# Placing the sums, the small products and GpSimd's splits in the slots of an attention kernel

### What does this kernel compute?

```python
def block(x):                      # x: (16, 512, 128)
    e = layernorm(x)
    q, k, v = e @ Wq.T + bq, e @ Wk.T + bk, e @ Wv.T + bv       # 16 heads of 8
    p = softmax(q @ k.T / sqrt(512)) * triu(ones(512, 512))     # mask after softmax
    a = layernorm(e + p @ v) * gamma + beta
    x = x + layernorm(a)
    h = gelu(ternary_linear(layernorm(x), w_up))                # 128 -> 512
    return x + layernorm(ternary_linear(h, w_down))             # 512 -> 128
```

### Which lines change?

- `sum_step` does all three groups of products in the odd slot of each step; before, they were divided between the even and the odd slot, except in steps 0 and 8 of a sequence.
- The small products of TensorE (transposes, projections, down products, the sums of squares) move to even slots, and the instructions of the other engines that go with them.
- GpSimd's six splits move: the three of Q from -66, -64, -62 to -62, -61, -56, the three of K from -61, -60, -59 to -55, -53, -46. The stores that follow move with them.
- VectorE's output instructions move from 94 and 96 to 93 and 94, GpSimd's placing of the values from -23 to -24.

```diff
--- before.py
+++ after.py
@@ -277,10 +277,10 @@
                         rest_of_setup()
                 if due(n, -74) is not None:
                     xn_store(due(n, -74))
-                if due(n, -61) is not None:
-                    parts_out(due(n, -61), 0, Q_PART)
-                if due(n, -58) is not None:
-                    parts_out(due(n, -58), 1, K_PART)
+                if due(n, -55) is not None:
+                    parts_out(due(n, -55), 0, Q_PART)
+                if due(n, -45) is not None:
+                    parts_out(due(n, -45), 1, K_PART)
                 if due(n, -32) is not None:
                     rows_in(due(n, -32))
                 if due(n, -6) is not None:
@@ -291,8 +291,8 @@
                     xn_back(due(n, 8))
                 if due(n, 28) is not None:
                     x_back(due(n, 28))
-                if due(n, 97) is not None:
-                    o_out(due(n, 97))
+                if due(n, 95) is not None:
+                    o_out(due(n, 95))
 
             for n in range(FIRST, LAST):
                 slot(n)
@@ -366,32 +366,29 @@
                                             start=True, stop=True)
                 last.then_inc(sm["up_ready"], 1)
 
-            def sum_step(b, w, half):
+            def sum_step(b, w):
                 quad, kt = w // T, w % T
                 i, g = quad % 2, quad // 2
                 n = (2 * w) % RING
                 first, final = i == 0 and kt == 0, i == 1 and kt == T - 1
-                if half == 0:
-                    if w == 0:
-                        wait(pe, sm["v_copied"], b + 1)
-                    if first:
-                        wait(pe, sm["sumsT_done"], 2 * b + g)
-                    wait(pe, sm["exp_done"], UNITS * b + 2 * w + 2)
+                if w == 0:
+                    wait(pe, sm["v_copied"], b + 1)
+                if first:
+                    wait(pe, sm["sumsT_done"], 2 * b + g)
+                wait(pe, sm["exp_done"], UNITS * b + 2 * w + 2)
+                for j in range(4):
+                    nc.tensor.matmul(sums[32 * j:32 * j + 32, kt * P:], v_one[b % 2][:, kt, i, 8, :],
+                                     probs[n + j // 2][:, j % 2, kt * P:], start=first, stop=False)
+                wait(pe, sm["masked"], UNITS * b + 2 * w + 2)
+                for j in range(4):
+                    last = nc.tensor.matmul(sums[32 * j:32 * j + 32, kt * P:(kt + 1) * P],
+                                            v_only[b % 2][:, kt, i, 4 * g + j, :], diag[n + j // 2][:, j % 2, :],
+                                            start=False, stop=False)
+                if kt:
                     for j in range(4):
-                        nc.tensor.matmul(sums[32 * j:32 * j + 32, kt * P:], v_one[b % 2][:, kt, i, 8, :],
-                                         probs[n + j // 2][:, j % 2, kt * P:], start=first, stop=False)
-                if half == (kt < T - 1):
-                    wait(pe, sm["masked"], UNITS * b + 2 * w + 2)
-                    for j in range(4):
-                        last = nc.tensor.matmul(sums[32 * j:32 * j + 32, kt * P:(kt + 1) * P],
-                                                v_only[b % 2][:, kt, i, 4 * g + j, :], diag[n + j // 2][:, j % 2, :],
-                                                start=False, stop=False)
-                if half == 1:
-                    if kt:
-                        for j in range(4):
-                            last = nc.tensor.matmul(sums[32 * j:32 * j + 32, 0:kt * P], v_one[b % 2][:, kt, i, 4 * g + j, :],
-                                                    probs[n + j // 2][:, j % 2, 0:kt * P], start=False, stop=final)
-                    last.then_inc(sm["summed"], 1)
+                        last = nc.tensor.matmul(sums[32 * j:32 * j + 32, 0:kt * P], v_one[b % 2][:, kt, i, 4 * g + j, :],
+                                                probs[n + j // 2][:, j % 2, 0:kt * P], start=False, stop=final)
+                last.then_inc(sm["summed"], 1)
 
             def transpose4(src, ready):
                 for t in range(T):
@@ -460,32 +457,27 @@
                     max_unit(*max_at(n))
                 if due(n, U1) is not None:
                     up_fill(due(n, U1), 1)
-                if step_at(n):
-                    b, w, half = step_at(n)
-                    if w % (STEPS // 2):
-                        sum_step(b, w, half)
-                    elif half == 1:
-                        sum_step(b, w, 0)
-                        sum_step(b, w, 1)
-                if due(n, -73) is not None:
-                    xn_transpose(due(n, -73))
-                if due(n, -69) is not None:
-                    q_project(due(n, -69))
-                if due(n, -67) is not None:
-                    k_project(due(n, -67))
-                if due(n, -65) is not None:
-                    v_project(due(n, -65))
-                if due(n, -7) is not None:
-                    shift_transpose(due(n, -7), 0)
-                if due(n, 9) is not None:
-                    shift_transpose(due(n, 9), 1)
+                if step_at(n) and step_at(n)[2] == 1:
+                    sum_step(step_at(n)[0], step_at(n)[1])
+                if due(n, -72) is not None:
+                    xn_transpose(due(n, -72))
+                if due(n, -68) is not None:
+                    q_project(due(n, -68))
+                if due(n, -66) is not None:
+                    k_project(due(n, -66))
+                if due(n, -64) is not None:
+                    v_project(due(n, -64))
+                if due(n, -6) is not None:
+                    shift_transpose(due(n, -6), 0)
+                if due(n, 10) is not None:
+                    shift_transpose(due(n, 10), 1)
                 if due(n, 70) is not None:
                     xr_transpose(due(n, 70))
-                for t, at in enumerate((75, 77, 78, 80)):
+                for t, at in enumerate((76, 78, 80, 82)):
                     if due(n, at) is not None:
                         down(due(n, at), t)
-                if due(n, 82) is not None:
-                    square_sums(due(n, 82))
+                if due(n, 86) is not None:
+                    square_sums(due(n, 86))
                 if score_at(n):
                     score_unit(*score_at(n))
                 if due(n, U0) is not None:
@@ -607,20 +599,20 @@
                 for half, at in enumerate((-76, -75)):
                     if due(n, at) is not None:
                         norm_x(due(n, at), half)
-                for which, at in enumerate((-69, -67)):
+                for which, at in enumerate((-68, -66)):
                     if due(n, at) is not None:
                         whole(due(n, at), which)
-                for which, at in enumerate((-68, -66)):
+                for which, at in enumerate((-67, -65)):
                     if due(n, at) is not None:
                         high(due(n, at), which)
                 if due(n, -67) == 0:
                     setup_bv()
                 if due(n, -14) is not None:
                     copy_values(due(n, -14))
-                if due(n, -7) is not None:
-                    shift_copy(due(n, -7), 0)
-                if due(n, 9) is not None:
-                    shift_copy(due(n, 9), 1)
+                if due(n, -6) is not None:
+                    shift_copy(due(n, -6), 0)
+                if due(n, 10) is not None:
+                    shift_copy(due(n, 10), 1)
                 for half, at in enumerate((44, 45)):
                     if due(n, at) is not None:
                         norm_a(due(n, at), half)
@@ -635,8 +627,8 @@
                 for f, at in ((0, 74), (2, 75)):
                     if due(n, at) is not None:
                         square(due(n, at), f)
-                if due(n, 80) is not None:
-                    t_copy(due(n, 80))
+                if due(n, 82) is not None:
+                    t_copy(due(n, 82))
                 if n == SETUP:
                     setup_ff()
 
@@ -783,11 +775,11 @@
                 if due(n, -81) is not None:
                     wait(dve, sm["rs1"], due(n, -81))
                     aggregate("1", due(n, -81))
-                if due(n, -73) is not None:
-                    xnT_clamped(due(n, -73))
-                    is_valid(due(n, -73))
-                if due(n, -65) is not None:
-                    v_add(due(n, -65))
+                if due(n, -72) is not None:
+                    xnT_clamped(due(n, -72))
+                    is_valid(due(n, -72))
+                if due(n, -64) is not None:
+                    v_add(due(n, -64))
                 if due(n, -9) is not None:
                     split_shift(due(n, -9), 0)
                 if due(n, 7) is not None:
@@ -822,15 +814,15 @@
                         statistics("c", y[due(n, at) % 2], half)
                 if due(n, 61) is not None:
                     aggregate("c", due(n, 61))
```

(38 more changed lines are left out.)

### What does the profiler show before the change?

The page is one execution under the profiler, slowest core; times in us unless marked ns, Lnnn a source line. Parts: engine busy times, 40 slices in busy tenths (PEclk is TensorE's granted clock), DMA queues, the critical chain, the costliest instruction groups (busy, mean ns, idle before and its releaser), DMA issues.

```text
span 1063.2 us, 24458 instructions
## 1 busy us (share of the span) xinstructions
PE 903.9 (85%) x9197; PEld 353.6 (33%) x9197; DVE 832.7 (78%) x1489; ACT 760.1 (71%) x1043; POOL 650.9 (61%) x1217
## 2 busy tenths in 40 slices
PE   3358988898999999898999989898999998999844
PEld 1112332343434333343434333343434333333322
DVE  2488998789797979889797979889797979795320
ACT  2205777787777777787777887787777787878732
POOL 5424364767675756667676666767675766465752
PEclk9998999999999989899999999999999999999966
DMA  4436161606152341605143251606152250400000
GB/s 103 93 89 131 33 130 34 129 23 116 37 101 73 64 110 32 140 23 104 50 86 88 52 122 32 141 22 120 34 101 73 52 111 19 76 13 23 21 4 16
DMA packets 100646, 74.92 MB, mean 70 GB/s; under 512 B 8488, under 2 KB 100392, under 8 KB 100520
## 3 DMA queue, kind: packets, MB, share of 16 engines
q1 hardware_dynamic: 100528, 73.36, 32.4%
HBM read 39.19 MB, written 34.08 MB: 69 GB/s over the span
## 4 chain that ended last, share of the span: by engine, by line
PE 45%; DVE 25%; issue 10%; ACT 9%; POOL 5%; DMA 4%; SPq 2%; POOLq 0%; ACTq 0%; DVEq 0%
DVE neg_max L690 16%; PE sums L381 9%; PE ring L341 7%; PE ring L355 6%; PE ring L365 6%; PE misc L442 6%; ACT probs L599 5%; PE sums L392 3%; DVE o_sb L772 3%; DMA k_rows<-part_dram 3%; PE sums L386 3%; ACT a_out L521 1%; PE misc L420 1%; PE misc L415 1%; DVE z L755 1%
## 5 line engine op out<-in xcount | busy, mean ns | idle before, releaser
L690 DVE TENSOR_REDUCE neg_max<-ring 128x2 f32<-128x1024 f32 x512 | 613.4, 1212 | 118.3 <-PE ring L355 116.7
L599 ACT ACTIVATE probs<-ring 128x1024 f32<-128x1024 f32 x512 | 520.5, 1023 | 182.5 <-PE ring L341 177.9
L885 POOL TENSOR_SCALAR_AFFINE_SELECT diag<-probs 128x256 f32<-128x256 f32 x512 | 211.3, 413 | 298.5 <-ACT probs L599 293.3
L355 PE MATMUL ring<-k_rows,q_rows 48*128 48x512 bf16 x1024 | 203.4, 395 | 45.8 <-ACT probs L599 28.8
L341 PE MATMUL ring<-q_rows,k_rows 50*128 50x512 bf16 x1024 | 202.2, 392 | 41.9 <-DVE neg_max L690 38.7
L381 PE MATMUL sums<-probs,v_one 128*32 128x512 f32 (+3 forms) x2048 | 194.4, 452 | 1.0 <-ACT probs L599 0.7
L341 PEld LDWEIGHTS ring<-q_rows,k_rows 50*128 50x128 bf16 x1024 | 49.3, 93 | 229.2 <-DVE neg_max L690 119.3
L392 PE MATMUL sums<-probs,v_one 128*32 128x128 f32 (+2 forms) x1536 | 121.1, 387 | 0.0
L386 PE MATMUL sums<-diag,v_only 128*32 128x128 f32 x2048 | 107.7, 283 | 1.5 <-POOL diag L885 1.4
L355 PEld LDWEIGHTS ring<-k_rows,q_rows 48*128 48x128 bf16 x1024 | 50.3, 95 | 111.5 <-ACT probs L599 65.0
L386 PEld LDWEIGHTS sums<-diag,v_only 128*32 128x32 f32 x2048 | 49.4, 109 | 83.7 <-issue 54.5
(11 more groups left out here) (116 smaller groups left out, 1011.2 us busy)
## 6 DMA issues: line engine op xcount, KB each, us to landing
part_dram<-parts SPq DMA_DIRECT2D x192, 128.0 KB, 2.4
q_rows<-part_dram SPq DMA_DIRECT2D x32, 384.0 KB, 6.5
k_rows<-part_dram SPq DMA_DIRECT2D x32, 384.0 KB, 10.1
x_in<-in_L_attn_embedded_dram SPq DMA_DIRECT2D x16, 256.0 KB, 3.1
xn_dram<-xn SPq DMA_DIRECT2D x16, 256.0 KB, 2.4
xn_res<-xn_dram SPq DMA_DIRECT2D x16, 256.0 KB, 3.1
x_res<-in_L_attn_embedded_dram SPq DMA_DIRECT2D x16, 256.0 KB, 2.9
out_dram<-o_sb SPq DMA_DIRECT2D x16, 256.0 KB, 8.7
```

Of the source, the lines that this page charges most:

```text
L355: last = nc.tensor.matmul(ring_of("max", b, u)[:, hp, :], q_rows[b % 2][r:r + ROWS, pair, qt * P:(qt + 1) * P], k_rows[b % 2][r:r + ROWS, ...
L599: nc.scalar.activation(probs[s % RING][:, :, :], ring_of("score", b, s)[:, :, :], ACT.Exp, scale=INV_SQRT_S).then_inc(sm["exp_done"], 1)
L690: nc.vector.tensor_reduce(neg_max[:, 2 * (u // T):2 * (u // T) + 2, u % T], ring_of("max", b, u)[:, :, :], AX_X, ALU.max, negate=True).the ...
L885: nc.gpsimd.affine_select(out=diag[s % RING][:, :, :], in_=probs[s % RING][:, :, kt * P:(kt + 1) * P], compare_op=ALU.is_ge, fill=0.0, bas ...
```

### What were the times without the change?

| what | value |
|---|---|
| median of three runs | 1064.66 us |
| profiled execution, time / span | 1064.95 / 1063.2 us |
| granted TensorE clock, mean | 0.972 |
| busy: TensorE / VectorE / ScalarE / GpSimd | 903.9 / 832.7 / 760.1 / 650.9 us |
| row maximum (L690, VectorE) | 512 x 1.212 us |
| exponential (L599, ScalarE) | 512 x 1.023 us |
| a maximum fill (L355) and a score fill (L341), two matmuls each | about 0.39 us a matmul in flight, 203.4 and 202.2 us in all |
| sums: L381, L386, L392 | 194.4, 107.7, 121.1 us |

### What did the forecast say?

VectorE was taken to bound the kernel where the gain should come, with TensorE close behind. From 1064.7 us, 25 off for the moved splits and 3 added for empty even slots gave 1043 us, 8 times in 10 between 1022 and 1064.

### Did it help?

The kernel now needs 2.6% less time.

The changed kernel takes 1035.19 us in the median (1034.09 to 1036.86, four runs); beside it the kernel before took 1062.72 us (1059.75 to 1067.75). The ratio is 0.9738, with a 95% interval of 0.9694 to 0.9781: 27.5 us less.

The account below looks back on a forecast made before the run.

Parts of the forecast that it names:

- VectorE bounds the kernel where the gain should come; relieving it gives 25 us: VectorE holds nearly all of 545 to 561 us; moving GpSimd's splits frees 30 us of it, 25 on the path.
- The stretching itself: VectorE's output pairs and z, slowed beside GpSimd's splits: 16.7 + 13.3 = 30 us of VectorE to come back.
- on TensorE nothing is removed: On TensorE the sums of a step only gather in a burst of some 1.65 us in the odd slot; no gain booked.
- 3 us for even slots without a small product: Three empty even slots per sequence leave TensorE waiting for the exponential; 3 us charged, mostly hidden behind VectorE.
- its bound of 17 us: Upper bound for the three empty even slots: 3 x 16 x 0.35 = 17 us.
- The 0.35: About 0.35 us open on TensorE in an empty even slot, before the next row-maximum fill gets its exponential.
- The other side: Burst delays fills, VectorE starves 0.35 us at half or more of 256 steps: about 1090 us; slower by over 1%: 0.12.

### Why the prediction had the right time and the wrong cause

**The main cause.** The change is faster because the sums of a step stand together, so that TensorE goes into a series of sums 16 times a sequence and not 30 times, and because a small product stands in most of the even slots, so that this costs no waiting. Over three sequences in the middle, TensorE's busy time fell from 54.2 to 51.6 us a sequence with the same matmuls, the time in which it stood still (open time) stayed near 5, and the sequence went from 59.3 to 56.9 us; from sequence 2 to 12 that is 26.7 us (11 x 2.43) of the 27.5 measured. With the sums together and the small products moved, but GpSimd's splits back at their old slots, the kernel took 1034.8 us, against 1035.2 with them moved.

Neither of the two parts does it alone, and they don't add up. The sums together alone took 1092.8 us against 1061.6 before. The small products moved alone took 1050.4, 11.2 us less than before: there TensorE's busy time did not fall (54.7 us), but the waits of score fills for VectorE's maximum did, from 38.7 to 9.1 us. With the sums together on top of that, the time fell by another 15.6 us (1034.8; 18 us by the ratios 0.9890 and 0.9716, each to its own runs of before) and the busy time to 52.0 us. Where the splits had been moved too, putting the sums together brought 13.0 us (1048.2 to 1035.2). So about half of the 27.5 us or somewhat more is shown to be the sums', given the moved products; the rest comes with the products.

**Where TensorE's time went.** The same kind of step (products of 384, 128 and 128 columns) in both kernels; TensorE's timeline, start, us, instruction. L355 is a maximum fill and L341 a score fill, "sums" are the sums of the step, "misc" a small product. Before, in two slots:

```profile
576.61 0.38 PE L355 MATMUL ring<-k_rows,q_rows 48*128 48x512 bf16 x2
576.92 0.85 PE L381 MATMUL sums<-probs,v_one 128*32 128x384 f32 x8
577.70 1.16 PE L442 MATMUL misc<-downT,hT 128*128 128x128 f32 x8
578.79 0.39 PE L341 MATMUL ring<-q_rows,k_rows 50*128 50x512 bf16 x2
579.02 0.38 PE L355 MATMUL ring<-k_rows,q_rows 48*128 48x512 bf16 x2
579.33 0.43 PE L386 MATMUL sums<-diag,v_only 128*32 128x128 f32 x8
579.57 0.40 PE L392 MATMUL sums<-probs,v_one 128*32 128x128 f32 x8
579.91 0.39 PE L341 MATMUL ring<-q_rows,k_rows 50*128 50x512 bf16 x2
```

After, in one:

```profile
561.54 0.38 PE L355 MATMUL ring<-k_rows,q_rows 48*128 48x512 bf16 x2
561.85 0.85 PE L380 MATMUL sums<-probs,v_one 128*32 128x384 f32 x8
562.52 0.40 PE L384 MATMUL sums<-diag,v_only 128*32 128x128 f32 x8
562.74 0.40 PE L389 MATMUL sums<-probs,v_one 128*32 128x128 f32 x8
563.08 0.39 PE L341 MATMUL ring<-q_rows,k_rows 50*128 50x512 bf16 x2
```

No wait stands in either. The starts give 0.78 + 0.58 = 1.36 us for the sums before and 1.23 after. The products of 384 columns take 0.67 us when more sums follow, and 0.78 when a product of another array form (128 rows by 128 columns of the array, where the sums use 128 by 32) does: leaving the sums costs 0.11 us, entering them another 0.02. Two more pairs of the kernel before show that it goes by the form. A fill behind 384 columns of sums follows after 0.79 us, like the small product, though its weight load takes 93 ns and that of the small product 191. And a small product of the sums' own form (L454, into another buffer) follows the sums after 0.22 us, as one sum does the other:

```profile
590.70 0.85 PE L381 MATMUL sums<-probs,v_one 128*32 128x384 f32 x8
591.49 0.39 PE L341 MATMUL ring<-q_rows,k_rows 50*128 50x512 bf16 x2
...
643.70 0.40 PE L386 MATMUL sums<-diag,v_only 128*32 128x128 f32 x8
643.92 1.06 PE L454 MATMUL misc<-h,ones 128*32 128x128 f32 x32
```

A maximum fill is followed after 0.31 us by sums or a small product, but after 0.22 by a score fill of its own form, another 0.09 us. Fourteen of a sequence's sixteen steps were divided before; at 0.13 to 0.15 each that is 1.8 to 2.1 us. From start to start and without waits, the sums of a sequence take 21.6 us before and 19.5 after, and 21.4 to 21.5 and 19.5 to 19.6 in the other kernels with the sums divided and together. The rest of the 2.65 us is at the fills around them (18.7 and 18.1 us); there the busy time is less firm, since a fill with a wait behind it counts to the end of its record (0.38 us) and one with none only to the next start. The Trainium skill, in TensorEngine Tiling (Array Packing), section Key Properties, says that a change of the tiling mode drains TensorE. The rows agree in direction: in these sequences the array form changes 73.7 times per sequence before and 58.7 times after, and they show the price above, which depends on the two forms. The count alone does not give the time: with the sums together and the small products where they were, it is 51.0, and TensorE's busy time is 51.9 to 52.0 us, not less than the 51.6 of the changed kernel.

**Step: VectorE bounds the kernel where the gain should come; relieving it gives 25 us.** Half right. In the old order it was so: the splits moved alone took 1044.0 us against 1063.6, 19.6 us of the 25, and one part of the missing is TensorE's wait for K's rows, 18.9 us in all where it was 4.8. But the gain is not to be added to the rest of the change. With the sums together and the small products in even slots, the chain that ended last is 59% TensorE and 18% ScalarE, and moving the splits, which took 18.9 us off VectorE there, moved nothing (1034.8 and 1035.2 us). The stretching itself was read rightly, in place and in size: 31.7 us of VectorE's busy time came back where 30 were predicted (20.6 in the output instructions, 11.1 in z, the product of the sums with the inverse denominators). The Trainium skill, in SBUF — State Buffer, section Who interferes with whom, says that a VectorE instruction with two inputs in SBUF contends with a GpSimd instruction that reads SBUF, and that the order of issue decides which is blocked. The trace agrees. An output instruction that began 0.10 us before a split kept its 0.34 us, and the split took 1.25 us where 1.16 is usual; the next one began behind the split's start and took 1.25 us, up to 0.15 us behind the split's end.

**Step: on TensorE nothing is removed.** This is the step that failed. No instruction was removed, but 2.65 us a sequence of its busy time was. I had added up the three groups of sums by their busy time (194.4 + 107.7 + 121.1 us, now 192.4 + 103.4 + 118.3) and never asked what a series of them costs at its two ends: 0.13 us more for each step that is divided (1.36 and 1.23 us).

**Step: 3 us for even slots without a small product.** Mis-sized, and by more than its bound of 17 us: the waits of maximum fills for the exponential rose from 28.8 to 70.1 us. In a sequence of the middle the three empty even slots have 0.68, 0.69 and 0.94 us open, not 0.35 (the last had 0.71 before). The 0.35 took off two fills at 0.39 us each, but a fill starts 0.22 us after the one ahead of it, and the exponential starts 0.43 us after its own fill. Slots counted as filled have waits too: 0.78 us ahead of the half of the up product, and 1.20 (1.06 before) and 0.35 us behind the two transposes of 0.18 us. These rows of the changed kernel show the first of the empty slots (TensorE's and ScalarE's timeline):

```profile
536.07 0.39 PE L341 MATMUL ring<-q_rows,k_rows 50*128 50x512 bf16 x2
536.29 0.38 PE L355 MATMUL ring<-k_rows,q_rows 48*128 48x512 bf16 x2
...
536.50 1.94 ACT L591 ACTIVATE probs<-ring 128x1024 f32<-128x1024 f32 x2 [0.73 <-PE ring L341]
536.51 0.38 PE L341 MATMUL ring<-q_rows,k_rows 50*128 50x512 bf16 x2
...
537.58 0.39 PE L355 MATMUL ring<-k_rows,q_rows 48*128 48x512 bf16 x2 [0.68 <-ACT probs L591]
```

It did not show in the time because the waits of score fills for VectorE's maximum went at the same time, from 38.7 to 6.5 us, so that the open time of a sequence moved only from 5.05 to 5.30 us.

**The other side** was put as about 1090 us, if the late fills leave VectorE without work once a step. That is the time of the sums together by themselves: 1092.8 us, and 1089.5 with the splits moved. But the wait that made it was TensorE's for ScalarE's exponential, 110.3 us where it was 28.8; and moving the small products removes it, 1089.5 to 1035.2 us.

So that 1043 us came near 1035 is in part luck: errors cancelled. In the order of the forecast, the splits were to bring 25 us and brought 19.6 by themselves, and the rest was to cost 3 us and brought 8.8 on top of them (1044.0 to 1035.2). Without the splits the rest brings the whole gain, 28.8 us against the runs beside it (1063.6 to 1034.8), so in the finished kernel the 25 us stand for nothing, and what took their place was not booked at all.

What stays open: how the 11 us of the small products moved alone divide. That kernel also has the output instructions one or two slots earlier. Its output instructions, z and the instruction ahead of z took 58.3 us of VectorE where the kernel before has 74.1, with the splits at their old slots, so part of the gain is the same relief of VectorE; the two were not run apart. For the 4.0 us that the start costs no experiment was made.

### What carries over to other kernels?

Look at what a series of matmuls costs where it begins and ends, not only at how long its matmuls are. Here groups of the same array form were cheaper together (1.23 us against 1.36), but only with something independent in the slot they left: without it the wait for the next free buffer took more than was saved. Parts of a change need not add up when they act on the same loop; put back one part in the finished kernel as well as trying it alone. Before booking relief of an engine, ask whether another is as near to the period: here TensorE was at work for 54.2 of 59.3 us.

### What was not expected of the hardware?

- Each divided step cost TensorE 0.13 us more in the sums than the same matmuls in one series (1.36 and 1.23 us), with no wait in the rows, and from a maximum fill to the next start it is 0.31 us ahead of a change of form, 0.22 ahead of a fill.
- An instruction of VectorE that starts just behind one of GpSimd's splits is held until 0.15 us after the split's end (1.25 us for 0.34), and one that starts 0.10 us ahead of it is not.
- The sums together alone made the kernel 31 us slower (2.9%), and with the small products moved as well 28.8 us faster.
- The middle sequences of the changed kernel take 56.88 us each to the hundredth, with VectorE's stretched instructions (splits at the old slots) and without.
